# Graph tiles of a fused GNN, attention and expert layer: second-layer products one tile later, counts gathered one tile further ahead

**Profile.** The page is one execution under the profiler, slowest core; times in us unless marked ns, Lnnn a source line. Parts: engine busy times, 40 slices in busy tenths (PEclk is TensorE's granted clock), DMA queues, the critical chain, the costliest instruction groups (busy, mean ns, idle before and its releaser), DMA issues.

```text
span 1400.0 us, 20256 instructions
## 1 busy us (share of the span) xinstructions
PE 1285.5 (92%) x6004; PEld 984.1 (70%) x6005; DVE 709.7 (51%) x1884; ACT 428.9 (31%) x760; POOL 251.5 (18%) x295
## 2 busy tenths in 40 slices
PE   5799999989898998999899989598999999999994
PEld 4454452678786886888678868376877888887883
DVE  5797765747463354235422432646364455436552
ACT  2022212235343233224322322422252243225431
POOL 2300000304102201320132002202721111111111
PEclk8599996999998998999999999799999999999998
DMA  9500000063424423451333443205673355336522
GB/s 352 208 1 1 1 31 0 1 212 119 137 72 133 119 79 117 102 139 65 114 97 84 139 147 72 86 10 150 193 237 68 54 136 140 57 61 187 167 48 35
DMA packets 71812, 145.94 MB, mean 104 GB/s; under 512 B 11555, under 2 KB 12289, under 8 KB 71749
## 3 DMA queue, kind: packets, MB, share of 16 engines
q1 hardware_dynamic: 54212, 99.39, 21.0%
q0 software_dynamic: 17536, 45.77, 15.6%
HBM read 86.47 MB, written 58.67 MB: 104 GB/s over the span
## 4 chain that ended last, share of the span: by engine, by line
PE 67%; DMA 12%; DVE 7%; issue 7%; POOL 4%; ACT 1%; POOLq 1%; DVEq 1%; SPq 0%; ACTq 0%
PE B L1867 19%; PE B L1717 15%; PE B L1509 15%; PE B L1724 6%; DMA own<-hidden,idxO 5%; PE B L1660 3%; PE B L1803 3%; PE B L1552 2%; DMA xg<-slots 2%; POOL slots L712 1%; POOL chosen_ids L602 1%; PE B L1848 1%; PE B L1743 1%; DMA out_rows<-y,y_tok 1%; PE B L1909 1%
## 5 line engine op out<-in xcount | busy, mean ns | idle before, releaser
L1867 PE MATMUL B<-GUWH,xtH 128*128 (+1 forms) x344 | 145.0, 422 | 0.8 <-DVE xtL L1342 0.8
L703 POOL DMA_INDIRECT out_rows<-y,y_tok x44 | 68.6, 1558 | 380.0 <-ACT y L938 370.0
L1867 PE MATMUL B<-GUWL,xtH 128*128 (+1 forms) x344 | 136.7, 397 | 0.0
L1867 PE MATMUL B<-GUWH,xtL 128*128 (+1 forms) x344 | 136.6, 397 | 0.0
L1308 DVE SCALAR_TENSOR_TENSOR owtL<-B,owtH 128x512 fp32r<-128x512 f32 x21 | 14.5, 692 | 145.3 <-ACT owtH L863 145.3
L1084 DVE TENSOR_SCALAR key<-iota_key,keyT,neg_win 128x320 bf16<-128x320 int16 x240 | 87.8, 366 | 0.0
L1660 PE MATMUL B<-GH,conv 128*128 128x512 f32 x210 | 81.9, 390 | 0.0
L1660 PE MATMUL B<-GL,conv 128*128 128x512 f32 x210 | 81.8, 389 | 0.0
L1867 PE MATMUL B<-DNWH,htH 128*128 x176 | 75.3, 428 | 1.7 <-DVE htL L1342 1.7
L1867 PEld LDWEIGHTS B<-GUWH,xtL 128*128 128x128 f32 x344 | 65.1, 189 | 15.8
L1293 DVE TENSOR_TENSOR tr<-B,b 128x512 f32<-128x512 f32 x40 | 27.7, 691 | 92.6 <-PE B L1717 91.4
(11 more groups left out here) (361 smaller groups left out, 2906.2 us busy)
## 6 DMA issues: line engine op xcount, KB each, us to landing
raw<-in_L_ffn_expert_gate_up SPq DMA_DIRECT2D x16, 1024.0 KB, 5.4
slots<-fill SPq DMA_DIRECT2D x5, 2112.0 KB, 19.6
hidden<-tr SPq DMA_DIRECT2D x40, 256.0 KB, 2.0
xg<-slots SPq DMA_DIRECT2D x34, 264.0 KB, 2.7
raw<-in_L_ffn_expert_down SPq DMA_DIRECT2D x8, 1024.0 KB, 5.7
counts<-astage SPq DMA_DIRECT2D x10, 648.0 KB, 3.1
W1R<-in_L_gnn_Wr SPq DMA_DIRECT2D x4, 1024.0 KB, 5.9
W1R<-in_L_gnn_Wl SPq DMA_DIRECT2D x4, 1024.0 KB, 8.8
```

Of the source, the lines that this page charges most:

```text
L703: pool.indirect_dma_start(out=out, out_offset=bass.IndirectOffsetOnAxis(ap=y_tok[:, 0:1], axis=0), in_=y[:, :], in_offset=None, compute_op ...
L1867: last = pe.matmul(bank, rows[a][:, k, :], weights[b](k), start=k == 0 and n == 0, stop=k == KD - 1 and n == 2)
```

**Timings so far.**

- Median of 3 runs: 1399.31 us (1399.07 to 1401.28)
- Profiled execution, its own time: 1401.73 us
- Its span, first to last instruction: 1400.0 us
- TensorE's mean granted clock: 0.948 of full
- Busy, PE / DVE / ACT / POOL: 1285.5 / 709.7 / 428.9 / 251.5 us
- The four runs of chosen tiles: 416.8 to 875.6 us, between the first layers

**Task.**

```python
# x: 1250 x 512; src, dst: 21250 edges; 4 experts, 2 layers, top 2 of 4
gates = softmax(x @ gate_W + gate_b); top_v, top_i = top_k(gates, 2)
inv_deg = 1 / max(number of edges into a node, 1)
def sage_conv(h, W_l, b_l, W_r):
    aggr = segment_sum(h[src], dst, n) * inv_deg
    return aggr @ W_l + b_l + h @ W_r
for e in range(4):
    h = xn
    for l in range(2):
        h = relu(sage_conv(h, Wl[e, l], bl[e, l], Wr[e, l]))
    expert_outs.append(h)
out = sum over the chosen two experts of gate * expert_out
```

**Change tried.** The products of a tile (`own_transposed`, `summed_product`, `own_product`) are all done one tile later, behind the aggregation of the next tile; an expert's last tile has them after block 0 of the next expert's first layer. The order on PE in a tile is now `summed(g)`, `counts_back(g+1)`, `own_transposed(g-1)`, `summed_product(g-1)`, transposes of `agr`, `own_product(g-1)`; an expert's first tile has no products. `counts_back(g+1)` comes directly behind `summed(g)` in all tiles, and so POOL gathers the counts of tile `g+2` (not `g+1`) in tile `g`, ahead of `own_rows(g)`. A third `metas` holds the gate column one tile longer. SP waits for an expert's last gather of `own` ahead of overwriting `hidden`. There is one more gather of counts in all (23).

```diff
@@ sync
+                if i == 0 and e > 0:
+                    s, _ = tiles_of(sp, e)
+                    wait_first(sp, "ow_in", s * 16)
                 sp.dma_start(hidden[i * P:(i + 1) * P, :], tr[i % 2][:, :]).then_inc(t_out[i % 2], 16)
...
+        wait_first(sp, "ar_in", made * 16 + 32)
@@ gpsimd, next_counts(g, taken)
-            pool.wait_ge(S["cv_pe"], g + 1)
-            wait_first(pool, "meta_ok", g + 1)
-            take(0, g + 1)
+            pool.wait_ge(S["cv_pe"], g + 2)
+            wait_first(pool, "meta_ok", g + 2)
+            take(0, g + 2)
...
+        pool.wait_ge(S["cv_pe"], 1)
+        pool.wait_ge(S["meta_ok"], 1)
+        take(0, 1)
+        pool.wait_ge(S["g_idx"], 2)
+        row_counts()
...
-                    own_rows(g, g * 3 + 1)
                     next_counts(g, g * 3 + 2)
-                    add_chosen(g - 1, g * 3 + 3)
+                    own_rows(g, g * 3 + 3)
+                    add_chosen(g - 1, g * 3 + 4)
@@ scalar, chosen_tile(g, first), behind the scaling of agr
-            if first:
-                counts_high(g + 1)
-            else:
-                own_high(g)
+            counts_high(g + 1)
+            if not first:
+                own_high(g - 1)
             act.wait_ge(S["agt_pe"], g + 1)
             act.activation(agt[0][:, :, :], bank4(3), ACT.Copy).then_inc(S["agt_h"], 1)
-            if first:
-                own_high(g)
-            else:
-                counts_high(g + 1)
@@ vector, chosen_tile(g, first), new order
+                counts_rest(g + 1)
+                dve.tensor_copy(metas[2][:, :], metas[1][:, :]).then_inc(S["g_chain"], 1)
+                dve.wait_ge(S["g_chain"], g * 2 + 1)
                 dve.tensor_copy(metas[1][:, :], metas[0][:, :]).then_inc(S["g_chain"], 1)
...
                 dve.tensor_copy(metas[0][:, :], arow[:, INV:AROW]).then_inc(S["meta_ok"], 1)
+                if not first:
+                    own_low(g - 1)
+                dve.wait_ge(S["agt_h"], g + 1)
+                rest(agt[1][:, :, :], bank4(3), agt[0][:, :, :]).then_inc(S["agt_l"], 1)
+                if not first:
+                    epilogue(g - 1, e, 2)
+                    dve.wait_ge(S["ep_done"], g)
@@ tensor, block 0 of the next first layer, then chosen_tile(g, first)
                 if i == 0 and e > 0:
+                    own_transposed(tiles_before(pe, count, e) - 1)
                     summed_product(tiles_before(pe, count, e) - 1, e - 1)
+                    own_product(tiles_before(pe, count, e) - 1)
...
-                if first:
-                    counts_back(g + 1)
-                else:
-                    own_transposed(g)
+                counts_back(g + 1)
+                if not first:
+                    own_transposed(g - 1)
                     summed_product(g - 1, e)
                 pe.wait_ge(S["ag2_s"], g + 2)
...
-                if first:
-                    own_transposed(g)
-                else:
-                    counts_back(g + 1)
-                own_product(g, e, first)
+                if not first:
+                    own_product(g - 1)
```

More of the change, by code:

```diff
@@ L200, in program @@
     yg = here("yg", [P, D], F32)
-    metas = [here(f"meta{s}", [P, 16], F32) for s in "BC"]
+    metas = [here(f"meta{s}", [P, 16], F32) for s in "BCD"]
     idx = [here(f"idx{s}", [P, 1], U32) for s in "AOY"]
@@ L206, in program @@
     padid = here("padid", [P, 16], U32)
-    gs = here("gs", [P, GTILES + 1, 16], U32)
+    gs = here("gs", [P, GTILES + 2, 16], U32)
     place[0] = W20
@@ L271, in program @@
     hidden = nc.dram_tensor("hidden", [ROWS, D], F32, kind="Internal").ap()
-    chosen_ids = nc.dram_tensor("chosen_ids", [(GTILES + 1) * P, 16], U32, kind="Internal").ap()
+    chosen_ids = nc.dram_tensor("chosen_ids", [(GTILES + 2) * P, 16], U32, kind="Internal").ap()
     slots = nc.dram_tensor("slots", [(TILES + 1) * P, ROW], F32, kind="Internal").ap()
@@ L429, in _ @@
         row_bias(b2, 0, 1, "b2_in")
-        sp.dma_start(chosen_ids.rearrange("(t p) c -> p t c", p=P), padid[:, :].unsqueeze(1).to_broadcast([P, GTILES + 1, 16]))\
+        sp.dma_start(chosen_ids.rearrange("(t p) c -> p t c", p=P), padid[:, :].unsqueeze(1).to_broadcast([P, GTILES + 2, 16]))\
             .then_inc(S["gs_fill"], 16)
@@ L447, in _ @@
                     else:
-                        s, _ = tiles_of(sp, e)
                         sp.wait_ge(S["pr_pe"], s)
@@ L660, in _ @@
             g = tiles_before(pool, count, e)
-            next_counts(g, g * 3 + 2)
-            own_rows(g, g * 3 + 3, (e + 2) * 16 * NT // 2)
+            next_counts(g, g * 3 + 3)
+            own_rows(g, g * 3 + 4, (e + 2) * 16 * NT // 2)
             pool.reg_add(count, count, 1)
@@ L666, in _ @@
                     g = pool.snap(count, min_val=e + 1, max_val=GTILES - GE + e)
-                    own_rows(g, g * 3 + 1)
                     next_counts(g, g * 3 + 2)
-                    add_chosen(g - 1, g * 3 + 3)
+                    own_rows(g, g * 3 + 3)
+                    add_chosen(g - 1, g * 3 + 4)
                     pool.reg_add(count, count, 1)
             g = tiles_before(pool, count, e + 1)
-            add_chosen(g - 1, g * 3 + 1)
+            add_chosen(g - 1, g * 3 + 2)
         wait_first(pool, "y2_added", tiles_made(pool) * 16 + 16)
@@ L888, in _ @@
                 act.activation(GH[:, i, :], tr[i % 2][:, :], ACT.Relu).then_inc(S["gh_done"], 1)
+                if e > 0 and i == 0:
+                    own_high(tiles_before(act, count, e) - 1)
                 for k in W2_AFTER.get(i, ()):
@@ L899, in _ @@
             chosen_tiles(act, count, e, n, chosen_tile, next_weights)
+        own_high(tiles_before(act, count, GE) - 1)
         for q in range(WB):
@@ L1258, in _ @@
         dve.tensor_copy(metas[0][:, :], arow[:, INV:AROW]).then_inc(S["meta_ok"], 1)
+        link(dve.memset(metas[1][:, :], 0.0))
         def counts_rest(g):
@@ L1270, in counts_rest, with own_low, epilogue @@
                 last.then_inc(S["cv_l"], 1)
-        def epilogue(g, e):
+        def own_low(g):
+            dve.wait_ge(S["owt_h"], g + 1)
+            dve.scalar_tensor_tensor(owt[1][:, :, :], bank4(4), 0.0, owt[0][:, :, :].bitcast(F32),
+                                     op0=ALU.max, op1=ALU.subtract).then_inc(S["owt_l"], 1)
+        def epilogue(g, e, meta_at):
             dve.wait_ge(S["pr_pe"], g + 1)
@@ L1278, in epilogue @@
             dve.wait_ge(S["ep_read"], g + 2)
-            dve.wait_ge(S["g_chain"], g + 1)
-            dve.tensor_scalar(yg[:, :], yg[:, :], 0.0, metas[1][:, 1 + e:2 + e], ALU.max, ALU.mult).then_inc(S["ep_done"], 1)
+            dve.tensor_scalar(yg[:, :], yg[:, :], 0.0, metas[meta_at][:, 1 + e:2 + e], ALU.max, ALU.mult).then_inc(S["ep_done"], 1)
         count = tile_counter(dve, "dve_chosen")
@@ L1299, in _ @@
                 if e > 0 and i == 0:
-                    epilogue(tiles_before(dve, count, e) - 1, e - 1)
+                    own_low(tiles_before(dve, count, e) - 1)
+                    epilogue(tiles_before(dve, count, e) - 1, e - 1, 1)
                 for k in W2_AFTER.get(i, ()):
@@ L1304, in _ @@
                     counts_rest(0)
[L1306 to L1309, removed]
             def chosen_tile(g, first):
-                if first:
-                    counts_rest(g + 1)
-                else:
[L1316 to L1319, removed]
-                if first:
-                    own_low(g)
-                else:
[L1323 to L1327, removed]
+                counts_rest(g + 1)
+                dve.tensor_copy(metas[2][:, :], metas[1][:, :]).then_inc(S["g_chain"], 1)
+                dve.wait_ge(S["g_chain"], g * 2 + 1)
                 dve.tensor_copy(metas[1][:, :], metas[0][:, :]).then_inc(S["g_chain"], 1)
-                dve.wait_ge(S["g_chain"], g + 1)
+                dve.wait_ge(S["g_chain"], g * 2 + 2)
                 dve.wait_ge(S["ag2_s"], g + 2)
@@ L1338, in _ @@
             chosen_tiles(dve, count, e, n, chosen_tile, next_weights)
-        epilogue(tiles_before(dve, count, GE) - 1, GE - 1)
+        own_low(tiles_before(dve, count, GE) - 1)
+        epilogue(tiles_before(dve, count, GE) - 1, GE - 1, 1)
         def low_part(dest_l, dest_h, bank, done_sem):
@@ L1726, in second_layer, with own_product @@
             return last
[L1728 to L1733, removed]
         def summed_product(g, e):
             pe.wait_ge(S["w2_l"], e * K2 + K2)
+            pe.wait_ge(S["ep_read"], g + 1)
             pe.wait_ge(S["agt_l"], g + 1)
-            second_layer(agt, KD, True).then_inc(S["pr_pe"], 1)
+            second_layer(agt, KD, False)
+        def own_product(g):
+            pe.wait_ge(S["owt_l"], g + 2)
+            second_layer(owt, 0, True).then_inc(S["pr_pe"], 1)
         def own_transposed(g):
@@ L1790, in chosen_tile @@
                 last.then_inc(S["agt_pe"], 1)
-                if first:
-                    own_transposed(g)
-                else:
```

(6 more changed lines are left out.)

**Forecast.** PE was taken to be bound by waits for the own rows' gather, mostly in first tiles, losing 42.2 us. Five new costs total 15.6, leaving 26.6 gained from the 1399.31 median: 1373 us predicted, range 1365 to 1390.

**Effect.** Run time went down by 1.5%.

The changed kernel takes 1376.52 us (median of 4 runs, 1375.04 to 1378.77), the kernel before beside it 1400.30. The ratio is 0.9847 (95% interval 0.9825 to 0.9869): 1.5% faster, 18 to 25 us of 1400; the medians stand 23.8 apart. The forecast was a gain of 26.6 us and a time of 1373 us.

The account below looks back on a forecast made before the run.

Parts of the forecast that it names:

- What is removed: Waits for own rows, mostly in the four first tiles: all 42.2 us lost would go if nothing took their place.
- Wait for `conv`: First tiles: PE waits for ACT's copy of the counts before `summed(g+1)`, 0.75 us each, 3.0 in all.
- Wait for the next counts: Second tiles: PE waits for the new critical gather of counts, 1.85 us each, 7.4 in all.
- the sign of being right: In each second tile, PE waits 1 to 3 us for `arow`, replacing the first tiles' own-row gather in the chain.
- rival B: Second tiles: the clock falls again behind the waits, 3.4 us an expert, time 1387 us; chance 0.26.
- A: The sum holds, with a full clock through the short waits: 1373 us, range 1366 to 1379; chance 0.61.
- Own rows and their split in the second tile: Second tiles: own rows' landing and operand split both tie with PE's demand; 0.4 us each, 1.6 in all.
- Between experts: Behind block 0, PE waits for DVE's low part of the last tile's own rows: 0.7 us three times, 2.1.
- The end: Last expert's last tile: PE waits 1.6 to 2.6 us for own rows; net cost 1.5 (0.8 to 3).
- The sum: Over all tiles: five costs lose 15.6 us again of the 42.2 removed, leaving 26.6 us gained.
- Slack of the other tiles: Other tiles: counts land about 4 us before PE asks, own rows a little less; hidden, at no cost.
- Rival C: First tiles: counts' gather becomes the bound; at 8.8 us in all four nothing is gained; slower, chance 0.07.

Follow-up runs that it names:

- e4: Kernel before, with own rows gathered from a copy of `x` filled early, without the wait for the tenth block of `hidden`; 1372.92 us, ratio 0.9819.
- e3: Changed kernel with the 3 MB shared-expert load on SP held until the counts of the last expert's second tile have landed; 1373.33 us, ratio 0.9820.
- e1: Changed kernel with the counts' transposes and copies back in their old places and their gather behind the own rows'; 1369.57 us, ratio 0.9790.
- e2: Changed kernel's early counts, but each tile's products in its own tile as before and own rows gathered ahead of counts; 1408.88 us, ratio 1.0076.
- e6: Products-later-alone kernel, shared load held, own rows' split between experts moved forward, next weights' split behind the second tile; 1363.03 us, ratio 0.9754.

**Why the prediction was right, step by step.**

*What is removed.* Right, and a little too small. A tile takes 12.00 us with no wait, not 12.1, so the loss before was 312.57 - 21 x 12.0 - 3 x 5.44 = 44.3 instead of 42.2 us. That the loss hangs on the own rows' gather, e4 shows: with the rows ready, 24 us go though nothing is moved.

*Wait for `conv`*: 0.75 each forecast, 0.74 measured, 3.0 in all.

*Wait for the next counts*: 7.4 forecast, 7.4 measured, but not as spread, so that the equal totals are luck: about 1.2 in three experts (the gather is 4.83 or less, and the half microsecond for the weights' load was not needed) and 3.7 in the last, outside the 1 to 3 us that were named as the sign of being right. The 3 MB of the shared expert stand behind the last expert's rows on SP, and I had priced that company like the 2 MB of the others. This is the mis-sized term. Its follow-up was rival B's: 2.7 us of halved clock in that expert (3.4 forecast for it). So A came true in three experts and B in one; e3 takes the long wait and the fall away. How wide A's margin was, the prediction did not know: it rested on one wait of 1.86 us with a full clock, and in e4 a wait of 2.2 us was followed by a halved clock in two experts of four. (A slip without effect on the sum: in expert 0 of the kernel before the clock was not back at 435 but at about 435.9; the window from 435 to 436 has 0.53.)

*Own rows and their split in the second tile*: ties, and nearly all won: 0.2 in place of 1.6. *Between experts*: 1.8 for 2.1. *The end*: PE waited 1.4 for own rows (1.6 to 2.6 forecast), and from the last product to the landing of the last add it is 7.5 us (850.98 to 858.52) for 8.1 before (875.62 to 883.70), as argued; net 0.9 for 1.5.

*The sum.* The changed windows are 288.87 us, where the same 268.3 would be work: 20.6 us are lost. Listed waits are 13.8 of it, the halved clock 2.7 (from the start of the counts' transposes to the next tile it is 10.38 us in the last expert's second tile, 7.70 in expert 0's), and the other 4.1 some 0.3 at each of the thirteen waits. I read these as the slow restart behind a wait (the first product behind the one for `conv` is 0.50 us long, in the steady rows 0.39); no run tested it. 44.3 - 20.6 = 23.7 gained, 26.6 forecast. The forecast is closer than its parts: what could be gained was 2.1 us too small and what is lost again 5.0 us too small, and the two errors take from each other.

*Slack of the other tiles*: as forecast, no wait in any tile from the third on, up to the own rows of the very last one. *Rival C*: nothing would have been gained had the gather taken 8.8 us in all four experts; it took 7.35 in one and 4.83 or less in three.

*The page's rate.* The Trainium skill ("DMA: Bandwidth & Descriptors", section on the anatomy of one DMA) would have made an estimate of 3.5 us for the gather of counts; the changed trace has 4.4 us at least and 4.6 at the median, so the measurement decides, as it did before.

What the prediction did not ask is whether the change is two changes. It is, and they have opposite signs (e1, e2). The order of before showed the reasons: `counts_back` at the end of the tile leaves the gather some 3.6 us more, and the same transposes cover the epilogue's read of `B[0]`.

**What to carry to other kernels.**

When work is delayed by one stage so that a late transfer has time, look at which transfer is asked for earliest in the new order, and leave everything that needs another transfer as late as it was; here the delay alone was worth more than the delay with an earlier demand for the next operand (e1 against the changed kernel), and that demand alone was a loss (e2). After such a change look for the engine that now does something else first: here the split of the next weights on ACT held up `agr` (e1), and moving it took that wait away (e6). Price a gather by the load that stands beside it in each place where it occurs, not by its median: one wait of 3.7 us that also halved the clock cost 6.4 us, the same wait in the other three experts 3.7 together.

**What had not been expected.**

How much a large load of another queue lengthens a gather: a gather of 664 KB took 4.66 us with the 3 MB load of another queue held back (e3), and 7.35 and 7.21 with it, though the load's first issue was 6.9 us ahead of the gather (794.77 against 801.62 in the changed kernel). Own rows (256 KB) asked for 2.8 us behind that load's first issue took 8.3 us in e1, against 3.4 at the median there.

That waits of equal length need not have equal consequences: in e4 2.2 us of idle PE were followed by a granted clock of 0.50 in the first tiles of two experts and of 1.00 in those of the other two.
